# The last four column panels of the matrix stay in on-chip memory for the second pass

### What does this kernel compute?

```python
h = relu(layernorm(x))
e = rows_scaled_and_mixed(h)            # per-row scale, 64x64 weights, plus h
h = adj @ (adj.T @ e)                   # pass 1: both products
x = x + layernorm(h) * gamma + beta + res
f = relu(layernorm(x))
neigh = (adj @ f) / (adj.sum(axis=1) + 1)   # pass 2
x = x + concat([f, neigh], -1) @ W.T
```

### Which lines change?

The last four panels (columns 4096 to 5119, transposed in the ring since pass 1) are not overwritten during the layer norms. When f is ready, VectorE and ScalarE copy its rows for these columns onto all four partition groups (two copies each per panel), and TensorE multiplies the four panels by them into the banks H, each main matmul of 512 columns cut into two of 256. The other columns follow in 40 pieces of 2 MB and ten slots; a slot is loaded when the panels that lay in it are multiplied, so no piece is loaded before f is ready. Each bank now takes two row groups, one per half of its partitions: for the first 32 pieces two pieces are multiplied in turn, and their slots are given back together. All partial sums start from what the four panels left in the banks. The small tiles hT and nT move out of the ring.

```diff
+
+    KEPT = 4
     GW = 512
     GROUPS = N // GW
-    HALVES = 5
-    UNITS = GROUPS * HALVES
+    PAIRS = 4
+    SETS = PAIRS + 2
+    UNITS = 4 * GROUPS
     SLOT = 2 * CHUNK
-    SLOTS = 9
+    SLOTS = RING // 2
...
@@ -100,7 +103,7 @@

         def flipped_main(i):
             at = i * CHUNKS % RING * CHUNK
-            return big[:, at:at + 4 * CHUNK].rearrange("p (a t c) -> p a t c", a=2, t=HT)
+            return big[:, at:at + 4 * CHUNK].rearrange("p (x a t c) -> p a x t c", x=2, a=2, t=CT)
...
@@ -108,13 +111,7 @@

         def piece(n):
             at = n % SLOTS * SLOT
-            return big[:, at:at + SLOT].rearrange("p (b c) -> p b c", b=8 if n % HALVES < 4 else 16)
-
-        TEMP = SLOTS * SLOT
-        hT = big[:, TEMP:TEMP + 6 * 512].rearrange("p (b n) -> p b n", b=6)
-        NT0 = TEMP + 6 * 512
-        assert NT0 + 2 * GW <= RING * CHUNK
-        nT = big[:, NT0:NT0 + 2 * GW].rearrange("p (u r) -> p u r", u=2)
+            return big[:, at:at + SLOT].rearrange("p (b c) -> p b c", b=8)
...
@@ -140,14 +137,23 @@
         sq = e_sb
         f_sb = e_sb
         res_n = cen
-        x1 = cen
+        c1 = res
+        x1 = res
+
+        cen_banks = cen[:, :, :].rearrange("p t e -> p (t e)").rearrange("p (b n) -> p b n", b=5)
+        nT = cen_banks[:, 0:2, :]
+
+        f_kept = t_sb
+
+        def hT(b):
+            return cen_banks[:, b, :] if b < 5 else obuf[:, :, :, :].rearrange("p u q e -> p (u q e)")

         H = [bank(f"H{b}") for b in range(6)]
         TT = bank("TT")
         TR = bank("TR")
         mid = [TR, TT, H[0], H[1], H[2]]
-        midg = [H[3], H[4], H[5], TR, TT]
...
-            if j < 4:
-                return [(place, rows_of[2 * (R - 8) + j % 2][:, :, c:c + w])]
-            return [(place[:, 8 * r:8 * r + 8, :], rows_of[2 * (R - 8) + r][:, :, c:c + w]) for r in range(2)]
+
+        ORDER = [4 * a + r for r in range(PAIRS) for a in range(2)] + [8, 9]
+
+        def place_of(n):
+
+            if n < 8 * PAIRS:
+                return ORDER[n // 8 * 2 + n % 2], n % 8 // 4, n // 2 % 2
+            return n // 4, n % 4 // 2, n % 2
+
+        def strip(g, n):
+
+            R, v, h = place_of(n)
+            c = 2048 * (g // 2) + 1024 * v + 512 * (g % 2)
+            first = 2048 * h + 1024 * (R // 4) if R < 8 else SPLIT
+            r = R % 4 if R < 8 else 2 * (R - 8) + h
+            rows_of = adj[first:first + 1024].rearrange("(m r k) c -> r k m c", m=8, r=G)[r]
+            return piece(n)[BLK * g:BLK * g + BLK, :, :], rows_of[:, :, c:c + 512]

         def loaded(n):

-            return sum(4 * 16 * (2 if m % HALVES == 4 and m // HALVES >= 8 else 1)
-                       for m in range(n % SLOTS, n + 1, SLOTS))
-
-        def panels_before(n):
-
-            return PANELS - 3 + (2 * n + 1) // CHUNKS
-
-        SP_ALONE = (7, 8)
-        FIRST = 4
+            return 4 * 16 * (n // SLOTS + 1)
+
+        def kept_steps(n):
+
+
+            slot = 2 * n + 1
+            return 2 * (slot // CHUNKS) + (1 if slot % CHUNKS < 2 else 2)
+
+        def wait_place(engine, n):
+            if n < SLOTS:
+                step = kept_steps(n)
+                engine.wait_ge(kept_first, 2 * G * ((step + 1) // 2))
+                if step >= 2:
+                    engine.wait_ge(kept_second, 4 * (step // 2))
+                    engine.wait_ge(rest_odd, 2 * CB * (PANELS + step // 2))
+            else:
+                engine.wait_ge(unit_used, n - SLOTS + 1)

         assert ALL % RING == 0

...
             return bank[:, :].rearrange("p (a s e) -> p s a e", a=2, s=4)[:, s]

         means = per_tile[:, 0:2 * TILES].rearrange("p (c t) -> p c t", c=2)
+
+        def factor_of(i):
+
+            return f_sb[BLK * i:BLK * i + BLK, MAIN:TILES, :].rearrange("p (r s) e -> p r s e", r=G)
+
+        def factor_on(i, q):
+
+            return f_kept[BLK * q:BLK * q + BLK, i % 2, :, :].rearrange("p (s r) e -> p r s e", r=G)

         def last_rows(n):
...
@@ -324,14 +355,10 @@
                     sp.wait_ge(rest_odd, 2 * CB * (i - 3))
                 sp.dma_start(natural(s), a_chunk[R][:, :, i * CW:(i + 1) * CW]).then_inc(full[s % RING], 16)
             for n in range(UNITS):
-                if n < SLOTS:
-                    sp.wait_ge(panel_used, 4 * panels_before(n))
-                    sp.wait_ge(rest_odd, 2 * CB * panels_before(n))
-                else:
-                    sp.wait_ge(unit_used, n - SLOTS + 1)
-                for g in range(4 if n in SP_ALONE else 2):
-                    for dst, src in strips(g, n):
-                        sp.dma_start(dst, src).then_inc(unit_full[n % SLOTS], 16)
+                wait_place(sp, n)
+                for g in range(2):
+                    dst, src = strip(g, n)
+                    sp.dma_start(dst, src).then_inc(unit_full[n % SLOTS], 16)
             sp.wait_ge(obuf_ready, GROUPS)
             for n in range(0, 3):
                 dst, src = last_rows(n)
...
+            def kept_panel(i):
+                main, rest = flipped_main(PANELS - KEPT + i), flipped_rest(PANELS - KEPT + i)
+
+                def to_main(x, b, r, a):
+                    p = slice(BLK * r, BLK * r + BLK)
+                    return pe.matmul(H[r][HALF * a:HALF * a + HALF, 256 * x:256 * x + 256], f_kept[p, i % 2, b, :],
+                                     main[p, a, x, :, b * BLK:(b + 1) * BLK], start=(i == 0 and x == 0 and b == 0),
+                                     stop=False, skip_group_check=True)
+
+                def to_rest(b, r):
+                    p, a, n = slice(BLK * r, BLK * r + BLK), b % 2, r % 2 * 256
+                    return pe.matmul(H[4 + r // 2][HALF * a:HALF * a + HALF, n:n + 256], f_kept[p, i % 2, b, :],
+                                     rest[p, :, b * BLK:(b + 1) * BLK], start=(i == 0 and b < 2 and r % 2 == 0),
+                                     stop=False, skip_group_check=True)
+
+                pe.wait_ge(kept_dve, 2 * i + 2)
+                pe.wait_ge(kept_act, 2 * i + 2)
+                for b in range(CB):
+                    for a in range(2):
+                        for r in range(G):
+                            mm = to_main(0, b, r, a)
+                            if b == CB - 1:
+                                mm.then_inc(kept_first, 1)
+                for b in range(0, CB, 2):
+
+                    pairs = ((PANELS + i) * CB + b) // 2
+                    for a in range(2):
+                        for r in range(G):
+                            to_main(1, b, r, a)
+                    pe.wait_ge(rest_odd, 4 * pairs)
+                    for r in (0, 2):
+                        for a in range(2):
+                            to_rest(b + a, r).then_inc(rest_even, 1)
+                    for a in range(2):
+                        for r in (1, 3):
+                            to_main(1, b + 1, r, a)
+                    for a in range(2):
+                        for r in (0, 2):
+                            mm = to_main(1, b + 1, r, a)
+                            if b == CB - 2:
+                                mm.then_inc(kept_second, 1)
+                    pe.wait_ge(rest_even, 4 * pairs + 4)
+                    for r in (1, 3):
+                        for a in range(2):
+                            to_rest(b + a, r).then_inc(rest_odd, 1)
...
+            pe.wait_ge(f_ready, 1)
+            for i in range(KEPT):
+                kept_panel(i)
+
+            for u in range(SETS):
+                wide = 2 if u < PAIRS else 1
+                for j in range(4):
+                    n = 8 * u + 2 * j if u < PAIRS else 4 * (u + 4) + j
+                    _, v, h = place_of(n)
+                    if u == 0 and j % 2 == 0:
+                        pe.wait_ge(f_ready, 1 + G * v + G)
+                    pe.wait_ge(unit_t_full, n + wide)
+                    for c in range(16):
+                        if n == UNITS - 1 and c == 8:
                             pe.wait_ge(unit_t_full, n + 2)
-                        a = HALF * (c % 2)
-                        mm = pe.matmul(H[R % 2][a:a + HALF, rows_in], f_sb[:, column_tile(v, c), :],
-                                       piece(n)[:, :, c * BLK:(c + 1) * BLK], start=(j == 0 and c < 2),
-                                       stop=(j == HALVES - 1 and c >= blocks - 2), skip_group_check=True)
-                    mm.then_inc(unit_used, 1)
+                        for w in range(wide):
+                            a = w if wide == 2 else c % 2
+                            mm = pe.matmul(H[u][HALF * a:HALF * a + HALF, 256 * h:256 * h + 256],
+                                           f_sb[:, column_tile(v, c), :], piece(n + w)[:, :, c * BLK:(c + 1) * BLK],
+                                           start=False, stop=(j == 3 and c >= 14), skip_group_check=True)
+                    mm.then_inc(unit_used, wide)
                     if j == 1:
-                        group_out_t(R)
-                        if R:
```

(202 more changed lines are left out.)

54 lines of the change are left out of this document (21 added, 33 removed).

### What does the profiler show before the change?

The page is one execution under the profiler, slowest core; times in us unless marked ns, Lnnn a source line. Parts: engine busy times, 40 slices in busy tenths (PEclk is TensorE's granted clock), DMA queues, the critical chain, the costliest instruction groups (busy, mean ns, idle before and its releaser), DMA issues. The chain is left out here.

```text
span 680.0 us, 16169 instructions
## 1 busy us (share of the span) xinstructions
PE 604.5 (89%) x7390; PEld 381.0 (56%) x7390; DVE 510.7 (75%) x310; ACT 111.5 (16%) x389; POOL 56.2 (8%) x79
## 2 busy tenths in 40 slices
PE   5879999999999999999999899988787757878675
PEld 4646666666666666666655596644554534445342
DVE  8996666666666696666679789599998878778783
ACT  5212222222222222211114040000000000000000
POOL 2910000000000000000000022001101101010020
PEclk9999999999999999999998988989999999878898
DMA  9999999999999999999999999999999999999990
GB/s 241 349 349 349 342 342 343 338 341 343 337 325 321 297 294 294 288 293 292 299 227 236 297 264 227 369 365 374 358 360 362 360 357 359 357 359 353 362 310 8
DMA packets 178809, 214.90 MB, mean 316 GB/s; under 512 B 12572, under 2 KB 137252, under 8 KB 178740
## 3 DMA queue, kind: packets, MB, share of 16 engines
q1 hardware_dynamic: 142912, 160.76, 76.0%
q10 hardware_dynamic: 34260, 51.79, 23.8%
q0 software_dynamic: 1568, 1.31, 0.6%
HBM read 211.21 MB, written 1.31 MB: 313 GB/s over the span
## 5 line engine op out<-in xcount | busy, mean ns | idle before, releaser
L807 DVE STREAM_TRANSPOSE big<-big 128x2048 f32<-128x2048 f32 x100 | 223.8, 2284 | 97.2 <-PE TT L435 97.2
L836 DVE STREAM_TRANSPOSE big<-big 128x4096 f32<-128x4096 f32 (+1 forms) x51 | 220.1, 4344 | 32.4 <-DMA big<-in_adj_dram 32.3
L593 PE MATMUL H<-big,e_sb 128*64 128x256 f32 (+1 forms) x1440 | 196.1, 429 | 49.0 <-DVE big L836 46.4
L593 PEld LDWEIGHTS H<-big,e_sb 128*64 128x64 f32 x1440 | 110.2, 146 | 130.6 <-DVE big L836 48.4
L435 PE MATMUL TT<-big,e_sb 128*64 128x256 f32 x1600 | 178.6, 382 | 4.6 <-DMA big<-in_adj_dram 3.5
L458 PE MATMUL H<-big,t_sb 32*64 32x512 f32 x2560 | 177.9, 590 | 0.0
L435 PEld LDWEIGHTS TT<-big,e_sb 128*64 128x64 f32 x1600 | 114.7, 138 | 60.7 <-DMA big<-in_adj_dram 5.2
L667 ACT COPY t_sb<-TR 32x126 f32<-32x126 f32 x320 | 81.7, 255 | 271.9 <-PE TR L447 267.6
L465 PE MATMUL H<-big,t_sb 32*64 32x256 f32 x1280 | 105.2, 375 | 3.2 <-issue 3.2
L458 PEld LDWEIGHTS H<-big,t_sb 32*64 32x64 f32 x2560 | 92.3, 131 | 18.6 <-DVE big L807 6.2
L465 PEld LDWEIGHTS H<-big,t_sb 32*64 32x64 f32 x1280 | 50.0, 131 | 56.7 <-issue 28.3
(11 more groups left out here) (130 smaller groups left out, 195.7 us busy)
## 6 DMA issues: line engine op xcount, KB each, us to landing
big<-in_adj_dram SPq DMA_DIRECT2D x100, 1024.0 KB, 12.2
big<-in_adj_dram SPq DMA_DIRECT2D x100, 512.0 KB, 17.5
big<-in_adj_dram ACTq DMA_DIRECT2D x92, 512.0 KB, 17.5
big<-in_adj_dram SPq DMA_DIRECT2D x8, 256.0 KB, 15.2
big<-in_adj_dram ACTq DMA_DIRECT2D x8, 256.0 KB, 15.2
big<-in_x_dram SPq DMA_DIRECT2D x5, 256.0 KB, 5.8
res<-cen ACTq DMA_DIRECT2D x16, 64.0 KB, 5.8
out_dram<-obuf POOLq DMA_DIRECT2D x32, 32.0 KB, 5.4
```

Source lines behind the costliest of these rows:

```text
L593: mm = pe.matmul(H[R % 2][a:a + HALF, rows_in], f_sb[:, column_tile(v, c), :], piece(n)[:, :, c * BLK:(c + 1) * BLK], start=(j == 0 and c ...
L807: dve.transpose(blocks, blocks).then_inc(flipped, 1)
L836: dve.transpose(blocks, blocks).then_inc(unit_t_full, 1)
```

### How long did it take before?

| | |
|---|---|
| median of three runs | 679.47 us |
| profiled execution | 681.76 us, span 680.0 us |
| PE (matmul) busy | 604.5 us, 89% |
| DVE busy | 510.7 us, 75% |
| ACT busy | 111.5 us, 16% |
| DMA | 214.90 MB, mean 316 GB/s |
| HBM read | 211.21 MB |

### What was predicted before the run?

The prediction took matrix loading at 358 GB/s to bound pass 2. It summed -5.5 (fewer bytes) + 2.5 (later resumption) + 2 (kept panels) - 2 (pass 1), tail unchanged, to -3 us: 676 us, range 663 to 692.

### Faster or slower?

The edit cost 0.94% of the run time.

The changed kernel takes 687.97 us (median of four runs, 685.55 to 689.12) against 678.65 us for the kernel before on the same chip; the ratio is 1.0094, with a 95% interval of 1.0054 to 1.0135. It is slower by about 0.9%, where 676 us and a small gain were forecast. The profiled execution took 686.94 us, 5.2 us more than that of the kernel before; the medians lie 9.3 us apart, since the one profiled execution lies 1.0 us under its median and the other 3.1 us over.

What follows compares the result with a forecast made beforehand.

Steps and rivals of the forecast that it cites:

- Loading sets the pace of pass 2, and only 2 MB leave the stretch in which it does: 5.5 us less: Pass 2 loading: 87.2 MB in 243.5 us before, 85.2 MB in 238 us now at 358 GB/s, 5.5 us less.
- Loading resumes 2.5 us later after f is ready: Start of pass 2: f at about 410, factor copies, then 128 instructions before the first slot frees; some 2.5 us later.
- The 1.5 us counted for the factor copies: Before the kept panels: copying f's rows for them was estimated at 1.5 us, part of the 2.5 us delay.
- A kept panel takes 15.2 us, so its slots come free at 345 GB/s, a little under the 358 GB/s of loading, and four panels lose 2 us: Kept panels: 320 instructions free 5.24 MB in 15.2 us, slightly under the load's pace; about 2 us lost over four.
- The slow case that the prediction named: Kept panels at some 19 us, slots at 276 GB/s, loading loses about 17 us: about 693 us; slower by over 2%, 0.15.
- TensorE's cost of a later piece: Pass 2 after the panels: a piece costs TensorE about 4.2 us, a load 5.9 us, so its backlog is worked off.
- Tail unchanged at 19 us: End of pass 2: the 19 us that follow the last landing stay as they were.
- Pass 1 ends 2 us earlier without VectorE's wait: End of pass 1: VectorE's 3.94 us wait for piece 0 and 4.45 us transpose go; counted as 2 us, TensorE being busy.

### Why was the prediction wrong?

The main cause of the measured 687.97 us: by the two profiled executions the change saved 13.5 us and brought two new losses of 18.6 us together. It saved little because most of the 21 MB that it leaves unloaded had come in while pass 1 ended and the layer norms ran (247 GB/s there before, 2 GB/s now). The first loss, 11.0 us, is loading that waited for slots: the kept panels gave them back late and unevenly, and TensorE, which ran short of instructions there, took 62.5 us for four panels that take 42.7 us without loads. The second, 7.6 us, is the tail: ScalarE's copy of finished sums stood behind four DMA issues. With the main matmuls of the kept panels left whole and that copy put ahead of the issues, and all else of the change kept, the kernel took 673.66 us, 0.9% under the kernel before instead of 0.9% over it; alone, the copy ahead of the issues gave 678.48 us and the whole matmuls 683.17 us.

- *Loading sets the pace of pass 2, and only 2 MB leave the stretch in which it does: 5.5 us less.* Right. From 409.5 to 658.5 us the changed kernel moves 249.0 us x 342 GB/s = 85.2 MB, as worked out, and nothing (2 GB/s) from 345 to 409.5 us, where the kernel before moved 247 GB/s, up to 417.5 us. With whole matmuls in the kept panels, loading took 236.0 to 237.5 us at 358 to 360 GB/s, against the 238 us of the sum.

- *Loading resumes 2.5 us later after f is ready.* Wrong, and small: 8.1 us from the first instruction of f to loading before, 8.0 us now. The 1.5 us counted for the factor copies came from no row; VectorE's first four took 1.8 us and ScalarE's 2.5 us.

- *A kept panel takes 15.2 us, so its slots come free at 345 GB/s, a little under the 358 GB/s of loading, and four panels lose 2 us.* This step failed. The panels did take 62.5 us together, as reckoned (61), but the loss was 11 us (249.0 instead of 238). An average rate of freed slots was compared with the rate of loading. The slots do not come free evenly: the last two of ten come with the end of the fourth panel, so in the 57 us from 409.5 to 466.5 us only 16.8 MB of matrix moved, where 358 GB/s would have moved 20.4 MB; that is 10 us of loading. Gone through slot by slot in the program's order of release, the prediction's own 15.2 us per panel and 5.9 us per load (2.1 MB at 358 GB/s) already give an estimated 8 us of lost loading; with the 10.7 us per panel of the run without loads they give under 1 us. The slow case that the prediction named, panels of 19 us, did not come: they took 15.6 us. The second half of the error is where the 15.2 us came from: 47.5 ns per matmul instruction, read from a stretch of pass 1 that mixes 512- and 256-column ones. With no load in flight the same instructions took 42.7 us for four panels, 33 ns each. The other 20 us are stops and slower running: TensorE was idle 11.9 of 62.5 us, and its granted clock was 0.86 of full speed against 0.94 without loads. The total fitted by accident. (TensorE's cost of a later piece, 32 instructions at 136 ns, is 4.4 us and not the 4.2 us written; both are under the 5.9 us of a load.)

- *TensorE's stops.* The prediction had no term for instructions. In the kept panels TensorE goes through 640 instructions per panel, weight loads included; with the loads of pass 2 in flight it stopped up to 3.4 us about every 256 of them, each time until shortly after a 16 KB packet of the instruction queue had moved. With those loads held until the panels were done, the stops vanished and the four panels took 42.7 us; the packets then began to move 0.3 to 1.4 us after TensorE had gone on to its next 256 instructions, instead of 3.0 to 4.7 us. The section "Instruction fetch mechanics" of the Trainium skill's page "Runtime: NRT & Kernel Launch" says that instructions are refilled in 16 KiB blocks of 256, and that the cost of crossing a 16 KiB boundary is "mostly hidden". The trace agrees on the block (9 packets, 0.15 MB, and stops 256 instructions apart), and differs on the cost here: it is hidden with no data in flight (42.7 us, no stop) and not hidden beside 297 GB/s of data.

- *Tail unchanged at 19 us.* This step failed too: 26.5 us. In the diff, ScalarE issues its loads up to `last + 10` ahead of the copy of a set's finished sums; the prediction didn't follow that order to the fourth set, where four issues stood ahead of the copy. Each of these held ScalarE for 2.8 us (11.06 us for four), the copy behind them came at 641.4 us, and TensorE and VectorE stood for 8.8 and 10.0 us while pieces landed. With the copy ahead of them the tail was 17.0 us.

- *Pass 1 ends 2 us earlier without VectorE's wait.* The direction was right and the size was not: 8.0 us. Of these 1.2 us are chance: one profiled execution was that much ahead of the other at 347 us already. The change made the other 6.8 us. With VectorE's transpose of piece 0 moved behind pass 1 in the kernel before, and nothing else, the stretch from there to TensorE's next stage became 3.5 us shorter. Of the 3.2 us left, 2.8 are two stops of TensorE beside the loads that the change takes out of this stretch, and each ends, like those in the kept panels, 2.7 to 2.8 us after an instruction packet began to move: a term that the prediction didn't have.

With the measured terms the sum is -5.5 + 11.0 + 0 - 8.0 + 7.6 = +5.1 us, the difference of the two spans: the two terms that the prediction put at 2 us and at nothing outweigh those in which it was right or too modest.

### What carries over to other kernels?

Before bytes are saved, ask in which stretch they travel: bytes that move behind other work cost little (here some 3 us of stops and 3.5 us of a transpose that waited for them), and saving them mostly leaves the transfers idle there. When a buffer is given back piece by piece, reckon with the moment of each release and above all of the last, not with an average rate. And an engine that both issues DMAs and copies results serves them in order: near the end, put the copy that others wait for ahead of the issues.

### What did the runs show of the hardware?

TensorE can run out of instructions in a stretch of many small matmuls while loads run: the same 1280 matmul instructions took 42.7 us alone and 62.5 us when loads ran beside them from the sixth us on (297 GB/s), with stops of up to 3.4 us about every 256 instructions of TensorE. Beside those loads the next instruction packet began to move 3.0 to 4.7 us after TensorE had gone on to a new block of 256 instructions, without them 0.3 to 1.4 us after. Whole matmuls, 768 instead of 1280, took 45 us, beside loads from the twelfth us on; 7.9 us of it were a wait for another engine. An issue of 512 KB on ScalarE's queue held the engine for 2.8 us while the loads ran at 353 GB/s on two queues; 512 KB at half of that rate would be an estimated 3.0 us.
